# Feed-forward bias as a TensorE product with a row of ones instead of a GpSimd addition

## The chip, the cores and the metric

The kernel runs on one core of one Trainium2 chip. The metric is device time in microseconds for one execution of the whole program; the median of the runs is what is compared.

## The reference

x has 4 x 1024 tokens of 256 channels, in fp32. Six blocks follow one another, each added to the running x:

```python
x = x + 0.5 * L0_ffn(layernorm(x))      # first layer, "ffn1"
x = x + L0_attn(layernorm(x))           # sparse-set attention
x = x + 0.5 * L0_ffn(layernorm(x))      # second layer, "ffn2", same weights
x = x + 0.5 * L1_ffn(layernorm(x))      # mixture of experts with a router
x = x + L1_attn(layernorm(x))           # linear attention
x = x + 0.5 * L1_ffn(layernorm(x))      # mixture of experts again

def L0_ffn(x, kernel, bias, a, b):
    w = simulate_quantize_int4(kernel)
    return (x @ w + bias) + (x @ a) @ b
```

The change concerns the term `bias` of `L0_ffn`, in both of its places. Since weights, the low-rank part and the factor 0.5 are folded into one matrix `s.ffn_w`, and half of the bias is kept in `s.ffn_bias`, a feed-forward layer is: x becomes x + xn · ffn_w + ffn_bias.

## The kernel before

The running x stays in SBUF (`s.x`, printed as `x_res`), as 32 tiles of 128 tokens (partitions) by 256 channels. A group is four tiles; there are eight groups, 0 to 7. Engines are programmed by hand, each with its own list and with semaphores between them. PSUM has eight banks of 512 fp32 columns; `full[bank]` counts what TensorE has filled, `taken[bank]` what another engine has emptied.

**First layer** (`first_ffn`). For each group: VectorE computes statistics and variance (`stats`, `var`), GpSimd the reciprocal root (`rstd`), VectorE the shift (`shifts`, line 265), ScalarE the normalized tiles (`norm`, line 379). TensorE transposes them (`turn`, eight transposes, line 127) into PSUM, ScalarE copies them back to SBUF (`copy`), and TensorE multiplies (`multiply`, line 344): per tile two fp32 products of 128x256, one per half of the 256 input channels, so eight products, which the trace shows as sixteen records. The four results fill two banks; group g uses banks 4 and 5 or 6 and 7, by turns. VectorE adds them to x (`update`, line 273) and takes the statistics for the next stage. Ahead of the update, GpSimd has added the bias to x once ScalarE has normalized it (`bias`, line 234, semaphore `biased`). TensorE's order is: turn 0, turn 1, then multiply g and turn g + 2 for each g. VectorE's order is written out by hand: the statistics of all groups and shifts, with the updates behind them.

Before that, GpSimd writes constants: the identity `s.ident`, the attention's masks and others, one behind the other in a chain, and then comes to `rstd(0)`.

**Second layer** (`ffn_router`). The same steps (transposes line 127, products line 1981, update line 1938, bias line 1913), but behind each update follows the router's front for the same group (`RouterFront`): variance, moments and normalization again on VectorE (`norm`, line 1709), minimum and maximum on VectorE (`extremes`), absolute value and counts on ScalarE (`absolute`, `under`, `count`), transposes of the normalized tiles (`turn_x`, line 1785) and of five statistics (`turn_s`, line 1794) on TensorE, their copies by ScalarE (`copy_s`, line 1763, `copy_x`, line 1756), the hidden layer (`hidden`, lines 1803 and 1804) and the logits (`logits`). TensorE's order in turn i of the loop is turn i+2, multiply i+1, turn_s i−2, turn_x i−1, hidden i−2, logits i−3. All products use banks 2 and 3, so products g+1 wait for `update(g)`. VectorE's order is update i, var i, moments, norm and extremes of i−1, finish i−2. SyncE's queue stores x and the normalized rows of each group to DRAM.

A stage ends with a barrier of all engines.

Of the kernel before, what the change touches and what calls it, by code (L numbers as in the profile page):

```python
# [17 lines left out]
ALU = mybir.AluOpType  # L18
# [7 lines left out]
P = 128  # L26
BATCH, SEQ, C = 4, 1024, 256
TOKENS = BATCH * SEQ
TILES = TOKENS // P
CC = C // P  # L30
GT = 4
# [96 lines left out]
    return ins  # L128


def first_ffn(nc, s, o, w_dram, b_dram, a_dram, lora_b_dram, x_dram):


# [2 lines left out]
    RANK = a_dram.shape[0]  # L136
    w, q = sb("w", [P, CC, C]), sb("q", [P, CC, C])
    aT, lb = sb("aT", [RANK, C]), sb("lb", [RANK, C])
    bias_raw = sb("bias_raw", [P, C])
    amax, top, top_row = sb("amax", [P, 1]), sb("top", [1, 1]), sb("top_row", [1, P])  # L140
    scale, rscale = sb("scale", [P, 1]), sb("rscale", [P, 1])
    mask_f = sb("mask_f", [P, 2 * P])
# [2 lines left out]
    shift = sb("shift", [P, TILES])  # L145
    w_in, lora_in, bias_in = sem("w_in"), sem("lora_in"), sem("bias_in")
    x_in = [sem(f"x_in{g}") for g in range(GROUPS)]
    (zeroed, ident_made, biased, amax_made, amax_turned, top_made, top_turned, lora_done, w_made, bias_made, mask_made,
     mask_turned, mask_taken, pool_chain, const_made, dve, var_made, rstd_made, shifted, normed) = (sem(n) for n in (
         "zeroed", "ident_made", "biased", "amax_made", "amax_turned", "top_made", "top_turned", "lora_done", "w_made",  # L150
         "bias_made", "mask_made", "mask_turned", "mask_taken", "pool_chain", "const_made", "dve", "var_made", "rstd_made", "shifted", "normed"))
    x_view = x_dram.rearrange("(g k p) c -> g p k c", k=GT, p=P)
    banks = Banks(st)
# [13 lines left out]
    with nc.Block(no_gpsimd_drain=True) as block:  # L167
        @block.sync
        def _(sp):
            sp.dma_start(w[:], w_dram.rearrange("(k p) f -> p k f", p=P)).then_inc(w_in, 16)  # L170
            sp.dma_start(aT[:], a_dram).then_inc(lora_in, 16)
            sp.dma_start(lb[:], lora_b_dram).then_inc(lora_in, 16)
            sp.dma_start(s.x[:, 0:GT, :], x_view[0]).then_inc(x_in[0], 16)
            banks.start(sp)
            for g in range(1, GROUPS):
                sp.dma_start(s.x[:, GT * g:GT * g + GT, :], x_view[g]).then_inc(x_in[g], 16)
                if g == 1:
                    sp.dma_start(bias_raw[:], b_dram.rearrange("(o c) -> o c", o=1).broadcast_to([P, C])).then_inc(bias_in, 16)

        @block.gpsimd  # L180
        def _(pool):
            chain = Chain(pool, pool_chain)
            nc.gpsimd.memset(s.mhalf[:], -0.5)
            nc.gpsimd.memset(s.ident[:], 0.0).then_inc(zeroed, 1)
            pool.wait_ge(zeroed, 1)
            nc.gpsimd.affine_select(out=s.ident[:], in_=s.ident[:], compare_op=ALU.not_equal, fill=1.0,
                                    base=0, pattern=[[-1, P]], channel_multiplier=1).then_inc(ident_made, 1)
            chain.link(nc.gpsimd.memset(mask_f[:], 0.0))
# [38 lines left out]
                pool.wait_ge(var_made, n + 1)  # L227
                nc.gpsimd.tensor_tensor(s.rstd[:, sl], s.veps[:, sl], s.mhalf[:, sl], ALU.pow).then_inc(rstd_made, 1)

            def bias(g):  # L230
                pool.wait_ge(normed, g + 1)
                pool.wait_ge(bias_made, 1)
                xg = s.x[:, GT * g:GT * g + GT, :]
                nc.gpsimd.tensor_tensor(xg, xg, s.ffn_bias[:].rearrange("p (o c) -> p o c", o=1)
                                        .broadcast_to([P, GT, C]), ALU.add).then_inc(biased, 1)

            for n in range(3):
                rstd(n)
            bias(0)
            rstd(3)  # L240
            bias(1)
            rstd(4)
            for g in range(2, GROUPS):
                bias(g)
                if g % 2:
                    rstd(len(ARRIVED) + g // 2 - 1)
            rstd(len(VARS) - 1)

        @block.vector
        def _(v):  # L250
# [17 lines left out]
            def update(g):  # L268
                u = u_m[g]
                v.wait_ge(full[u.bank], u.after(0))  # L270
                v.wait_ge(biased, g + 1)
                xg = s.x[:, GT * g:GT * g + GT, :]
                nc.vector.tensor_tensor(xg, xg, s.ps[:, u.bank:u.bank + 2, :].rearrange("p a (h c) -> p (a h) c", c=C),
                                        ALU.add).then_inc(taken[u.bank], 1)
                v.wait_ge(taken[u.bank], u.after(0))
                return tile_stats(nc, s, GT * g)
# [21 lines left out]
            chain.link(stats(0))  # L298
            var(0)
            v.wait_ge(bias_in, 16)  # L300
            nc.vector.tensor_scalar(s.ffn_bias[:], bias_raw[:], 0.5, None, ALU.mult).then_inc(bias_made, 1)
            chain.link(stats(1))
            shifts(0)
            var(1)
# [24 lines left out]
        @block.tensor  # L329
        def _(pe):  # L330
            def turn(g):
                u = u_t[g]
                pe.wait_ge(normed, g + 1)
                pe.wait_ge(taken[u.bank], u.before(0))
                transpose_group(nc, s, u.bank, xn[:, g % 2]).then_inc(full[u.bank], 1)

            def multiply(g):
                u = u_m[g]
                pe.wait_ge(taken[u_t[g].bank], u_t[g].after(0))
                pe.wait_ge(taken[u.bank], u.before(0))  # L340
                for k in range(GT):
                    out = s.ps[:, u.bank + k // 2, (k % 2) * C:(k % 2 + 1) * C]
                    for c in range(CC):
                        mm = nc.tensor.matmul(out, xnT[:, g % 2, c, k * P:(k + 1) * P], s.ffn_w[:, c, :],
                                              start=(c == 0), stop=(c == CC - 1))
                mm.then_inc(full[u.bank], 1)

            pe.wait_ge(ident_made, 1)
            pe.wait_ge(amax_made, 1)
            nc.tensor.transpose(s.ps[0:1, SMALL, 0:P], amax[:], s.ident[:]).then_inc(amax_turned, 1)  # L350
            pe.wait_ge(top_made, 1)
            nc.tensor.transpose(s.ps[:, SMALL, P:P + 1], top_row[:], s.ident[0:1, 0:1]).then_inc(top_turned, 1)
            pe.wait_ge(lora_in, 32)
            for k in range(CC):
                mm = nc.tensor.matmul(s.ps[:, LORA, k * C:(k + 1) * C], aT[:, k * P:(k + 1) * P], lb[:], start=True, stop=True)
            mm.then_inc(lora_done, 1)
            pe.wait_ge(w_made, 1)
            pe.wait_ge(mask_made, 2)
            for half in range(2):
                ins = nc.tensor.transpose(s.ps[:, SMALL, (2 + half) * P:(3 + half) * P], mask_f[:, half * P:(half + 1) * P], s.ident[:])  # L360
            ins.then_inc(mask_turned, 1)
            turn(0)
            turn(1)
            for g in range(GROUPS):
                if g == 1:
                    pe.wait_ge(mask_taken, 1)
                multiply(g)
                if g + 2 < GROUPS:
                    turn(g + 2)
# [1503 lines left out]
def ffn_router(nc, s, name, m):  # L1873
# [4 lines left out]
    shift = st.sb("shift", [P, TILES])  # L1878
    r = RouterFront(nc, st, s, m)
    sem = st.sem  # L1880
    all_var, all_rstd, shifted, normed, biased, dve = (sem(n) for n in ("all_var", "all_rstd", "shifted", "normed", "biased", "dve"))
    banks = Banks(st)
    r.bind(banks)
    full, taken = banks.full, banks.taken
# [15 lines left out]
    with nc.Block(no_gpsimd_drain=True) as block:  # L1900
# [6 lines left out]

        @block.gpsimd
        def _(pool):
            def bias(g):  # L1910
                pool.wait_ge(normed, g + 1)
                xg = s.x[:, GT * g:GT * g + GT, :]
                nc.gpsimd.tensor_tensor(xg, xg, s.ffn_bias[:].rearrange("p (o c) -> p o c", o=1)
                                        .broadcast_to([P, GT, C]), ALU.add).then_inc(biased, 1)

            for n, part in enumerate(PARTLY):
                pool.wait_ge(all_var, n + 1)
                nc.gpsimd.tensor_tensor(s.rstd[:, part], s.veps[:, part], s.mhalf[:, part], ALU.pow).then_inc(all_rstd, 1)
            bias(0)
            bias(1)  # L1920
            for i in range(GROUPS):
                if i + 2 < GROUPS:
                    bias(i + 2)
                r.rstd(pool, i)
                if i >= 1:
                    r.root(pool, i - 1)
            r.root(pool, GROUPS - 1)

        @block.vector
        def _(v):  # L1930
            chain = Chain(v, dve)

            def update(g):
                u = u_m[g]
                v.wait_ge(full[u.bank], u.after(0))
                v.wait_ge(biased, g + 1)
                xg = s.x[:, GT * g:GT * g + GT, :]
                nc.vector.tensor_tensor(xg, xg, s.ps[:, u.bank:u.bank + 2, :].rearrange("p a (h c) -> p (a h) c", c=C),
                                        ALU.add).then_inc(taken[u.bank], 1)
                v.wait_ge(taken[u.bank], u.after(0))  # L1940
                chain.link(tile_stats(nc, s, GT * g))
# [26 lines left out]
        def _(pe):  # L1968
# [6 lines left out]
            def multiply(g):  # L1975
                u = u_m[g]
                pe.wait_ge(taken[u_t[g].bank], u_t[g].after(0))
                pe.wait_ge(taken[u.bank], u.before(0))
                for k in range(GT):
                    for c in range(CC):  # L1980
                        mm = nc.tensor.matmul(s.ps[:, u.bank + k // 2, (k % 2) * C:(k % 2 + 1) * C],
                                              xnT[:, g % 2, c, k * P:(k + 1) * P], s.ffn_w[:, c, :],
                                              start=(c == 0), stop=(c == CC - 1))
                mm.then_inc(full[u.bank], 1)

            for what, g in ORDER:
                if what == "turn":
# [1037 lines left out]
```

## Time and profile before

| | |
|---|---|
| median of 3 runs | 1800.84 us (1800.36 to 1804.57) |
| profiled execution | 1800.5 us |
| its span, first to last instruction | 1798.8 us |
| mean granted TensorE clock | 0.907 of full speed |
| TensorE / VectorE / ScalarE / GpSimd busy | 84% / 54% / 41% / 31% |
| first layer | about 0 to 63 us |
| second layer with the router's front | about 600 to 717 us |

How to read the profile: an engine's busy time is a share of the whole span and hides which engine ends the waits of one stage. A timeline row gives start, duration, engine, line, operation, output and inputs with their shapes, how many records it merges, and in brackets the idle time ahead of it with what ended it. Matmuls are pipelined, so the durations of neighbouring records overlap; from start to start is the better measure. The clock rows give the share of full speed that the throttle granted to TensorE in a stretch.

### The profile page before, as it was taken

To read this page: it belongs to the slowest core of one execution; us is meant where nothing else is said; L and a number is where in the kernel's file an instruction comes from. 1 tells how busy PE (TensorE), PEld (TensorE's weight loads), DVE (VectorE), ACT (ScalarE), POOL (GpSimd) and SP (SyncE) were. 2 spreads that over 40 slices of the span, in tenths; PEclk is the share of its full clock that TensorE was granted. 3 is DMA by queue.
4 is the path that set the end of the run, shared out by engine and by line. 5 is a ranking of instruction groups with operands and counts; after the bars stand their busy time and mean duration, and the time that the engine had idled before them with its cause. 6 is when DMAs were issued, how large, how long until landed. Compare 5 with 4: busy or idle time off the path is not lost. (4 is left out here: it accounts for less than half of the span.)

```text
span 1798.8 us, 26975 instructions
## 1 busy us (share of the span) xinstructions
PE 1506.6 (84%) x9512; PEld 1150.9 (64%) x9512; DVE 968.8 (54%) x2696; ACT 729.0 (41%) x1775; POOL 563.1 (31%) x466
## 2 busy tenths in 40 slices
PE   6899989999998677549999996589995559999994
PEld 5566544555554554439989996355553549899994
DVE  8766677787883597755531111356565754521110
ACT  4222147666666385415323232123433425322331
POOL 6522200000000441221646445222111231637545
PEclk9998989999999898559999998799996569999997
DMA  3042462333300031325879974410113225879974
GB/s 103 18 144 111 119 125 55 78 55 79 55 26 2 19 111 62 146 46 187 229 205 248 257 230 64 129 36 24 47 47 124 76 71 191 231 215 248 265 193 46
DMA packets 113492, 212.10 MB, mean 118 GB/s; under 512 B 20085, under 2 KB 79386, under 8 KB 104154
## 3 DMA queue, kind: packets, MB, share of 16 engines
q1 hardware_dynamic: 87066, 178.93, 31.4%
q0 software_dynamic: 26304, 31.60, 11.5%
q8 instruction: 69, 1.13, 0.3%
q14 instruction: 53, 0.43, 0.1%
HBM read 158.71 MB, written 51.38 MB: 117 GB/s over the span
## 5 line engine op out<-in xcount | busy, mean ns | idle before, releaser
L952 DVE TENSOR_REDUCE attnm_top<-psum 128x1 f32<-128x384 f32 (+3 forms) x384 | 212.9, 597 | 56.7 <-PE psum L1037 52.6
L1174 ACT ACTIVATE attnm_prob<-psum 128x512 f32<-128x512 f32 (+1 forms) x384 | 192.1, 530 | 88.8 <-PE psum L1047 82.2
L2493 DVE SCALAR_TENSOR_TENSOR moe2e_h<-moe2e_gate,psum 128x160 f32<-128x160 f32 x160 | 50.6, 321 | 203.0 <-ACT moe2e_gate L2422 173.4
L2314 POOL DMA_INDIRECT out<-moe2e_y,moe_scatter_i x76 | 118.7, 1562 | 130.9 <-ACT moe2e_y L2448 69.9
L2493 DVE SCALAR_TENSOR_TENSOR moe1e_h<-moe1e_gate,psum 128x160 f32<-128x160 f32 x160 | 50.6, 321 | 202.6 <-ACT moe1e_gate L2422 161.0
L2314 POOL DMA_INDIRECT x_sum<-moe1e_y,moe_scatter_i x76 | 119.1, 1567 | 129.3 <-ACT moe1e_y L2448 71.5
L2369 PE MATMUL psum<-moe2e_xgT,moe_w_up 128*128 128x160 f32 x1024 | 152.4, 304 | 2.4 <-ACT moe2e_xgT L2438 2.4
L2369 PE MATMUL psum<-moe1e_xgT,moe_w_up 128*128 128x160 f32 x1024 | 152.2, 304 | 2.4 <-ACT moe1e_xgT L2438 2.4
L2369 PEld LDWEIGHTS psum<-moe2e_xgT,moe_w_up 128*128 128x128 f32 x1024 | 144.0, 193 | 4.8 <-issue 4.8
L2369 PEld LDWEIGHTS psum<-moe1e_xgT,moe_w_up 128*128 128x128 f32 x1024 | 143.9, 193 | 4.8 <-issue 4.8
L1346 POOL DMA_INDIRECT moe_xg<-xn_rows,moe_gather_i x80 | 84.3, 1054 | 168.3 <-DVE moe_gather_i L1531 102.0
L938 POOL TENSOR_TENSOR attnm_tail_v<-attnm_v_tail,attnm_tail_p 128x256 f32<-128x256 f32 x32 | 19.8, 620 | 343.9 <-PE psum L1089 284.4
L1035 PE MATMUL psum<-attn_mask_ts,ident_bf 128*128 128x128 bf16 x512 | 105.4, 226 | 10.2 <-DVE attnm_top L952 7.8
L1037 PE MATMUL psum<-attnm_k_hat,attnm_q_hat 96*128 96x512 bf16 (+3 forms) x384 | 107.2, 307 | 0.0
L1047 PE MATMUL psum<-attnm_q_hat,attnm_k_hat 99*128 99x512 bf16 (+1 forms) x288 | 98.5, 345 | 1.3 <-ACT attnm_prob L1174 0.6
L2422 ACT ACTIVATE moe1e_gate<-psum 128x160 f32<-128x160 f32 x160 | 47.3, 301 | 104.4 <-PE psum L2369 91.0
L2422 ACT ACTIVATE moe2e_gate<-psum 128x160 f32<-128x160 f32 x160 | 47.4, 301 | 103.8 <-PE psum L2369 91.0
L1035 PEld LDWEIGHTS psum<-attn_mask_ts,ident_bf 128*128 128x128 bf16 x512 | 50.1, 100 | 50.0 <-issue 24.3
L2382 PE MATMUL psum<-moe1e_h,moe_w_down 128*128 128x160 f32 x512 | 80.4, 300 | 2.1 <-ACT moe1e_yT L2430 1.2
L2382 PE MATMUL psum<-moe2e_h,moe_w_down 128*128 128x160 f32 x512 | 80.4, 300 | 2.1 <-ACT moe2e_yT L2430 1.2
L1060 PE MATMUL psum<-attnm_prob,attn_v_aug 128*32 128x512 f32 (+1 forms) x768 | 78.7, 527 | 0.0
L2382 PEld LDWEIGHTS psum<-moe2e_h,moe_w_down 128*128 128x128 f32 x512 | 72.9, 190 | 2.8 <-ACT moe2e_yT L2430 1.6
(407 smaller groups left out, 3246.9 us busy)
## 6 DMA issues: line engine op xcount, KB each, us to landing
moe_w_up<-in_expert_up SPq DMA_DIRECT2D x64, 1024.0 KB
moe_w_down<-in_expert_down SPq DMA_DIRECT2D x64, 512.0 KB
attnm_q_hat<-q_parts SPq DMA_DIRECT2D x72, 128.0 KB, 4.6
moe_a_up<-in_adapter_up SPq DMA_DIRECT2D x32, 256.0 KB
q_parts<-attnf_q_part SPq DMA_DIRECT2D x12, 512.0 KB, 2.8
attnm_k_hat<-k_parts SPq DMA_DIRECT2D x72, 64.0 KB, 2.3
x_res<-in_x SPq DMA_DIRECT2D x8, 512.0 KB, 8.3
v_tails<-attnf_v_tail SPq DMA_DIRECT2D x4, 1024.0 KB, 4.3
```

The source lines that it names most:

```text
L952: nc.vector.tensor_reduce(top[:, n // QUADS % 2, tiles[0]:tiles[-1] + 1, hh:hh + 1], s.ps[:, u.bank, 0:len(tiles) * width].rearrange("p (t ...
L1035: nc.tensor.matmul(out[:, width - P:width], s.identb[:], o.mask_ts[:, tile % 2, :], start=(i == 0), stop=False, skip_group_check=True)
L1037: ins = nc.tensor.matmul(out, q_hat[r][0:MROW, h, tile * P:(tile + 1) * P], k_hat[r][0:MROW, h, 0:width], start=False, stop=True, skip_gro ...
L1047: nc.tensor.matmul(s.ps[:, u.bank, at:GROUP], k_hat[r][0:MROW + NPART, h, j * P:(j + 1) * P], q_hat[r][0:MROW + NPART, h, g * GROUP + at:( ...
L1060: ins = nc.tensor.matmul(s.ps[32 * h:32 * h + 32, u.bank, at:GROUP], o.v_aug[:, first:first + 32], prob[:, i % NPROB, at:GROUP], start=(j ...
L1174: nc.scalar.activation(prob[:, i % NPROB, at:GROUP], s.ps[:, u.bank, at:GROUP], ACT.Exp).then_inc(taken[u.bank], 1)
L1346: pool.indirect_dma_start(self.xg[:, q, k, :], None, self.rows, bass.IndirectOffsetOnAxis(ap=self.gather_i[:, at:at + 1], axis=0), bounds_ ...
L2314: nc.gpsimd.indirect_dma_start(total, bass.IndirectOffsetOnAxis(ap=rows, axis=0), y[:, q, k, :], None, bounds_check=TOKENS + SPARE - 1, oo ...
L2369: ins = nc.tensor.matmul(s.ps[:, u.bank, half * CAP:(half + 1) * CAP], lhsT, xgT[:, q, c, k * CAP:(k + 1) * CAP], start=(c == 0), stop=(c ...
L2382: ins = nc.tensor.matmul(s.ps[:, u.bank, o * CAP:(o + 1) * CAP], lhsT, h[:, n % 2, i, :], start=(i == 0), stop=(i == PAIRS - 1))
L2422: nc.scalar.activation(gate[:, i, :], s.ps[:, u.bank, 0:CAP], ACT.Silu).then_inc(silu, 1)
L2493: nc.vector.scalar_tensor_tensor(out=h[:, n % 2, i, :], in0=gate[:, i, :], scalar=1.0 if i < INTER // P else SCALE_A, in1=s.ps[:, u.bank, ...
```

## The change

GpSimd's additions of the bias and their semaphore `biased` go away in both layers. Each group of products begins, for each of its two banks, with one product over all 512 columns: the stationary operand is column 0 of the identity, broadcast to 128 columns (a row of ones over 127 rows of zeros), the moving one is `s.ffn_bias` read twice. It opens the accumulation, and the other products add to it. `s.ffn_bias` holds the halved bias in partition 0 and zeros below, so GpSimd clears it near the start (ahead of `ident_made`) and VectorE writes one partition. The bias is fetched as one row and not broadcast to 128. TensorE waits once for `bias_made`, behind turn 1.

```diff
+def ffn_products(nc, s, bank, xnT):
+    for a in range(2):
+        nc.tensor.matmul(s.ps[:, bank + a, :].rearrange("p (h c) -> p h c", c=C), s.ident[:, 0:1].broadcast_to([P, P]),
+                         s.ffn_bias[:].rearrange("p (o c) -> p o c", o=1).broadcast_to([P, 2, C]), start=True, stop=False,
+                         skip_group_check=True)
+        for k in range(2 * a, 2 * a + 2):
+            for c in range(CC):
+                mm = nc.tensor.matmul(s.ps[:, bank + a, (k % 2) * C:(k % 2 + 1) * C], xnT[:, c, k * P:(k + 1) * P],
+                                      s.ffn_w[:, c, :], start=False, stop=(c == CC - 1), skip_group_check=True)
+    return mm
...
-    bias_raw = sb("bias_raw", [P, C])
+    bias_raw = sb("bias_raw", [1, C])
...
-                    sp.dma_start(bias_raw[:], b_dram.rearrange("(o c) -> o c", o=1).broadcast_to([P, C])).then_inc(bias_in, 16)
+                    sp.dma_start(bias_raw[:], b_dram.rearrange("(o c) -> o c", o=1)).then_inc(bias_in, 16)
...
-            pool.wait_ge(zeroed, 1)
+            nc.gpsimd.memset(s.ffn_bias[:], 0.0).then_inc(zeroed, 1)
+            pool.wait_ge(zeroed, 2)
...
-            def bias(g):
-                pool.wait_ge(normed, g + 1)
-                pool.wait_ge(bias_made, 1)
-                xg = s.x[:, GT * g:GT * g + GT, :]
-                nc.gpsimd.tensor_tensor(xg, xg, s.ffn_bias[:].rearrange("p (o c) -> p o c", o=1)
-                                        .broadcast_to([P, GT, C]), ALU.add).then_inc(biased, 1)
-
-            for n in range(3):
+            for n in range(len(VARS)):
                 rstd(n)
-            bias(0)
-            rstd(3)
-            bias(1)
-            rstd(4)
-            for g in range(2, GROUPS):
-                bias(g)
-                if g % 2:
-                    rstd(len(ARRIVED) + g // 2 - 1)
-            rstd(len(VARS) - 1)
...
-                v.wait_ge(biased, g + 1)
...
-            nc.vector.tensor_scalar(s.ffn_bias[:], bias_raw[:], 0.5, None, ALU.mult).then_inc(bias_made, 1)
+            v.wait_ge(zeroed, 2)
+            nc.vector.tensor_scalar(s.ffn_bias[0:1, :], bias_raw[:], 0.5, None, ALU.mult).then_inc(bias_made, 1)
...
-                for k in range(GT):
-                    out = s.ps[:, u.bank + k // 2, (k % 2) * C:(k % 2 + 1) * C]
-                    for c in range(CC):
-                        mm = nc.tensor.matmul(out, xnT[:, g % 2, c, k * P:(k + 1) * P], s.ffn_w[:, c, :],
-                                              start=(c == 0), stop=(c == CC - 1))
-                mm.then_inc(full[u.bank], 1)
+                ffn_products(nc, s, u.bank, xnT[:, g % 2]).then_inc(full[u.bank], 1)
...
             turn(0)
             turn(1)
+            pe.wait_ge(bias_made, 1)
```

In `ffn_router` the same is done: `bias` and its calls leave GpSimd's list, `update` no longer waits for `biased`, and `multiply` calls `ffn_products`.

## Rows read from the trace of the kernel before

**Rows 1.** The page: busy time and share of the span by engine.

```profile
PE 1506.6 (84%) x9512; PEld 1150.9 (64%) x9512; DVE 968.8 (54%) x2696; ACT 729.0 (41%) x1775; POOL 563.1 (31%) x466
```

**Rows 2.** Timeline of TensorE, first layer (start us, duration us, what, [idle before]).

```profile
20.06 3.62 PE L344 MATMUL psum<-ffn_w,ffn_xnT 128*128 128x256 f32 x16
...
32.87 5.38 PE L344 MATMUL psum<-ffn_w,ffn_xnT 128*128 128x256 f32 x16 [2.57 <-DVE x_res L273]
38.08 1.04 PE L127 MATMUL psum<-ident,ffn_xn 128*128 128x128 f32 x8
38.96 3.62 PE L344 MATMUL psum<-ffn_w,ffn_xnT 128*128 128x256 f32 x16
42.41 1.04 PE L127 MATMUL psum<-ident,ffn_xn 128*128 128x128 f32 x8
```

**Rows 3.** Timeline of VectorE, first layer.

```profile
20.32 2.30 DVE L265 SCALAR_TENSOR_TENSOR ffn_shift<-mean,rstd 128x8 f32<-128x8 f32 x1
...
31.50 1.22 DVE L273 TENSOR_TENSOR x_res<-x_res,psum 128x1024 f32<-128x1024 f32 x1
...
59.05 1.22 DVE L273 TENSOR_TENSOR x_res<-x_res,psum 128x1024 f32<-128x1024 f32 x1 [0.79 <-PE psum L344]
```

**Rows 4.** Single lines: instructions, duration ns min/median/max, first and last start.

```profile
L265 DVE SCALAR_TENSOR_TENSOR ffn_shift<-mean,rstd x5: 149/1587/2318, 13.4 to 34.1; 128x8 f32<-128x8 f32 x3, 128x4 f32<-128x4 f32 x2
...
L1709 DVE TENSOR_SCALAR ffn_r_xn<-x_res,mean,rstd x32: 400/408/2582, 626.3 to 691.9; 128x256 f32<-128x256 f32 x32
...
L1913 POOL TENSOR_TENSOR x_res<-x_res,ffn_bias x8: 2337/2362/2529, 607.6 to 666.7; 128x1024 f32<-128x1024 f32 x8
```

**Rows 5.** Timeline of TensorE, second layer.

```profile
612.65 4.28 PE L1981 MATMUL psum<-ffn_w,ffn_xnT 128*128 128x256 f32 x16
...
634.71 1.97 PE L127 MATMUL psum<-ident,ffn_xn 128*128 128x128 f32 x8 [5.84 <-ACT ffn_xn L2008]
636.47 4.32 PE L1981 MATMUL psum<-ffn_w,ffn_xnT 128*128 128x256 f32 x16
...
642.41 1.96 PE L1803 MATMUL psum<-ffn_r_xnT,r 128*128 128x512 f32 x4 [0.32 <-ACT ffn_r_statT L1763]
644.30 1.12 PE L1804 MATMUL psum<-ffn_r_statT,r1s 5*128 5x512 f32 x2
...
651.24 0.60 PE L1794 MATMUL psum<-ident,ffn_r_stat 128*5 128x128 f32 x4 [1.34 <-DVE ffn_r_stat L1727]
...
653.38 1.95 PE L1803 MATMUL psum<-ffn_r_xnT,r 128*128 128x512 f32 x4 [0.67 <-ACT ffn_r_statT L1763]
...
664.03 1.96 PE L1803 MATMUL psum<-ffn_r_xnT,r 128*128 128x512 f32 x4 [0.96 <-ACT ffn_r_statT L1763]
...
674.59 1.96 PE L1803 MATMUL psum<-ffn_r_xnT,r 128*128 128x512 f32 x4 [0.88 <-ACT ffn_r_statT L1763]
...
690.46 1.02 PE L1794 MATMUL psum<-ident,ffn_r_stat 128*5 128x128 f32 x4 [2.94 <-DVE ffn_r_stat L1727]
```

**Rows 6.** Timeline of VectorE, second layer.

```profile
634.28 3.41 DVE L1709 TENSOR_SCALAR ffn_r_xn<-x_res,mean,rstd 128x256 f32<-128x256 f32 x4
...
682.18 1.22 DVE L1938 TENSOR_TENSOR x_res<-x_res,psum 128x1024 f32<-128x1024 f32 x1 [1.51 <-PE psum L1981]
```

**Rows 7.** TensorE in the attention stage: a timeline row, then weight loads and products of line 689.

```profile
80.04 7.03 PE L689 MATMUL psum<-attnf_tailT,attnf_w 128*128 128x512 f32 x16
...
L689 PEld LDWEIGHTS psum<-attnf_tailT,attnf_w x64: 190/190/193, 79.9 to 190.9; 128*128 128x128 f32 x64
L689 PE MATMUL psum<-attnf_tailT,attnf_w x64: 592/592/595, 80.0 to 191.3; 128*128 128x512 f32 x64
```

**Rows 8.** Timeline of GpSimd at the start.

```profile
1.55 0.30 POOL L188 MEMSET ffn_mask_f<- 128x256 f32 x1
...
12.28 1.05 POOL L228 TENSOR_TENSOR rstd<-var_eps,minus_half 128x4 f32<-128x4 f32 x1
```

**Rows 9.** A stretch of the second layer: length, busy us (instructions) by engine, PEclk, DMA.

```profile
630.00:640.00 10.00, 5.29 (x22) 4.77 (x23) 9.72 (x26) 7.85 (x18) 5.12 (x3) 0.66 0.33 110
```

## Prediction: what it does to the time

> **What bounds the kernel now.** I read the page first, for the engines' shares [rows 1]: TensorE is busy 84% of the span, but that is a mean over stages, and the change touches only the two feed-forward stages (0 to 63 us and 600 to 717 us). So the views that decide are the timelines of single engines in those two stretches, with what each idle time waited for.
>
> First layer. From the third group of tiles on TensorE has no gap: batch of products, eight transposes, batch of products [rows 2]. A batch takes 42.41 − 38.96 = 3.45 us of its time, a set of transposes 38.96 − 38.08 = 0.88 us. The one real wait is the 2.57 us ahead of the third batch (32.87), ended by VectorE: `update(0)` has to empty the bank pair first, and it came at 31.50 [rows 3] because VectorE was late. VectorE's `shifts` at 20.32 took 2.30 us. It is one of five small operations of line 265 whose shortest takes 0.15 us and whose longest 2.32 us [rows 4]: GpSimd's bias addition began at that moment, and it takes 2.36 us, as all of them in the second layer do too [rows 4]. At the end VectorE waits for TensorE (0.79 us ahead of the update at 59.05), so the stage ends with TensorE.
>
> Second layer. In its loop TensorE does, per group, transposes, products, the router's turns, its hidden layer and its logits; the hidden layer's products come every 10.6 us (664.03, 674.59) [rows 5]. TensorE's waits are small, one or two per turn of the loop: 0.32, 1.34, 0.67, 0.96 and 0.88 us [rows 5]. All but the 1.34 are ended by ScalarE's copy of the statistics, the 1.34 by VectorE. Before that, in the ramp, the path goes to and fro: products 0, `update(0)`, products 1, `update(1)`, the router's norm on VectorE, ScalarE's `absolute` (which waits for it), `norm(4)`, the transposes at 634.71, products 3. Here too GpSimd holds VectorE up: the router's normalizations of line 1709 take 0.41 us in the median and 2.58 us at the longest [rows 4], and the four at 634.28 together 3.41 us [rows 6] where four medians would be 1.6. The last batch ends just ahead of `update(7)` at 682.18, which waited 1.51 us for it [rows 6]; behind it comes VectorE's and ScalarE's tail, with TensorE idle 2.94 us ahead of 690.46 for VectorE [rows 5]. Nothing in that tail is edited.
>
> **What the change removes.** Sixteen additions on GpSimd of 2.36 us each, 38 us of an engine that sets no end here. What they cost others is VectorE's stalls: 2.15 us (at 20.32), 2.17 us (the longest) and part of a third in the first layer, and four of about 2.1 us in the second. VectorE's relief helps only where VectorE ends a wait of TensorE: the 2.57 us once, the 1.34 us once.
>
> The Trainium skill's page "SBUF — State Buffer" (section "SBUF: two separate sides") says that a VectorE operation with two SBUF inputs or in its two-port mode and a GpSimd operation exclude each other for a whole instruction; the trace agrees, with 2.30 us against 0.15 us and 2.58 us against 0.41 us [rows 4].
>
> **What it adds: the price of a product with the row of ones.** Each group gets two fp32 products of 128x512. An fp32 product is two records in the trace. No row has a broadcast column as the stationary operand; the nearest are sixteen 128x512 fp32 records back to back at 80.04, 7.03 us with the 0.59 us of the last one [rows 7]: (7.03 − 0.59)/15 = 0.429 us per record, so 4 × 0.43 = 1.72 us per group. Each weight load takes 0.19 us [rows 7] and lies under the record ahead of it. Bounds: below, the products' own sixteen 256-column records in 3.45 us give 0.216 us each, so 0.431 us for 512 columns, and nothing is to be had there; above, the pair of 512-column records at 644.30, whose operand is 5 rows high, takes 1.12 us [rows 5], which less the 0.59 us of a lone record [rows 7] leaves 0.53 us from one to the next, or 2.1 us per group. I take 1.72, as here all operands are 128 rows high.
>
> The Trainium skill's page "TensorE: Matmul & The Clock Gate" (section "Part 3: Packing small matmuls — row/col tiling") says that a weight load overlaps running products only where the row groups differ. By that rule each of the four records would show its 0.19 us; the sixteen records in 7.03 us leave no room for it, so the row decides against it here, and it is kept as a rival.
>
> **First layer, sum.** TensorE from the first batch on, with no waits: group 0 and group 1 take 3.45 + 1.72 + 0.88 = 6.05 us each, so the third batch could start 12.10 us after 20.06, at 32.16, against 32.87: −0.71. `update(0)` must be done by then. It ended at 32.72; with two stalls gone (4.32 us) it ends at 28.4, so TensorE no longer waits. (If the relief failed to come, the batch would start at 32.9: +0.7.) The third batch took 38.08 − 32.87 = 5.21 us, slower at its start behind the wait (5.38 us long against 3.62 [rows 2]); without the wait it is 5.17: −0.04. Groups 3 to 7: 5 × 1.72 = +8.60. ScalarE needs about 3 us per group, VectorE under 4, both under the new 6.05. Start: GpSimd gets one more memset of 128x256, 0.30 us by the row at 1.55 [rows 8], ahead of a chain of constants that ends right when `rstd(0)` starts (12.28, one step behind the other), and that in turn gates `shifts(0)` and the first normalization: +0.30. The wait on `bias_made` is met at 12 us, long before the first batch at 20 us. The bias DMA of one row instead of 128 lies off every path. First layer: −0.71 − 0.04 + 8.60 + 0.30 = **+8.15 us**.
>
> **Second layer, sum.** On the path lie products 0, 1 and 3 to 7; those of group 2 are hidden, since VectorE is still on the router's extremes when they end. 7 × 1.72 = +12.04. Taken back: TensorE's five waits, each shorter than 1.72 us, behind which the later TensorE now arrives after its partner: 0.32 + 1.34 + 0.67 + 0.96 + 0.88 = −4.17. For this ScalarE must have the statistics copied when TensorE is through the router's transposes. Its row of work was done 0.96 us after TensorE got there; now TensorE comes 1.72 us later, and the copy itself hides behind the eight transposes. VectorE's loop shortens by 2.1 us while the period grows to about 11.4, so it ends nothing. The clock: the first batch takes 4.28 us against 3.62 in the first layer [rows 2, 5], and the fourth 4.32, behind transposes that followed an idle 5.84 us [rows 5]; the granted clock of 630 to 640 us is 0.66 of full speed, so both levels, 1.2 and 2.4 GHz, occur in it [rows 9]. I let the same stretch of time be slow as now. Second layer: **+7.87 us**.
>
> Total +16.0 us. The profiled execution took 1800.5 us (span 1798.8), so it would take 1816.5; the median of the runs is 1800.84, 0.3 above it, which gives **1816.9 us**. Everything behind the two stages shifts as it is.
>
> **The rivals.**
> - *The waits stay* (0.14). ScalarE's copy of the statistics has to wait for its transposes, which are themselves behind the longer batch; if that handshake, and not the arrival, makes the 0.32 to 1.34 us, they remain and only the columns add: 16.0 + 4.2 = +20.2, 1821.1 us. For it: all but one of the waits name this copy. Against: the copy is shorter than the eight transposes that run beside it.
> - *The loads show* (0.05), 4 × 0.19 us more for 15 groups: +11.4 on top, 1828.3 us. Against it the sixteen records; for it only that the stationary operand is of a kind no row shows.
> - *A denser TensorE keeps its clock* (0.08). The slow parts of products 0 and 3 (0.7 us each) and of their transposes (1.97 us at 634.71 against 1.04 us [rows 2, 5], so 0.9 us each) fall away: −3.2, 1813.7 us. Against: the idle time ahead of them (5.84 us at 634.71) stays about as long.
> - *VectorE and GpSimd set the pace* (0.03), the other side: if the stalls, not the columns, ruled both loops, their 4.3 us and 4 × 2.1 us would come back and the added columns would lie in TensorE's idle time: −12.7, 1788 us. This decides from the point at which TensorE waits over 1.72 us per group for VectorE. It does so once in the first layer (2.57) and never in the second (1.34).
> - *Nothing measurable* (0.04): columns and returned waits cancel. That needs 1.72 us of wait in every group; of the second layer's loops one has 2.0 and the others 0.9 or less, and the first layer has none after the third group.
>
> **How the numbers follow.** My own case has 0.66, with 1814.5 to 1819.5 as its range (memset, clock and copy, each under 1 us, and 15 × 0.1 for the switch of operand). The range reaches down to the clock's case and up past the waits' case and the upper bound of a record (15 × 0.38 = 5.7, 1822.6): 1812.5 to 1822.5, which leaves out the loads' rival, the two near or below zero, and a part of the tails. Within 0.3% (5.4 us) is about what a measurement of this kernel can't tell from no change. Slower 0.93, same 0.04, faster 0.03.
>
> **What the changed profile would show.** The third batch of the first layer starts near 32.5 with no wait for VectorE; batches follow at 6.05 us; `update(7)` comes near 67 instead of 59.05. The 128x8 `shifts` are all at 0.16 us and the router's normalizations of 0.41 us each all near that. In the second layer the loop's period is 11.4 us, the statistics waits are gone, `update(7)` comes about 16 us later than 682.18. The two products take 0.43 us per record. I am wrong if the records take 0.6, if the waits on ScalarE survive, or if anything behind the stages moves by other than the shift.

## The result: slower by about 1%, and the profile after

The changed kernel took 1821.3 us (median of 4 runs, 1818.5 to 1823.3) against 1802.4 us before (median of 4 runs beside it): a ratio of 1.0107 with a 95% interval of 1.0092 to 1.0122, so +19.3 us (16.6 to 22.0) where +16.1 was forecast. Run again later it gave 1.0086 (1.0069 to 1.0104), +15.5 us (12.4 to 18.8). The forecast lies between the two: the first interval misses it by half a microsecond, the second holds it. The 1821.3 us lie inside the stated range of 1812.5 to 1822.5 us, but above the 1814.5 to 1819.5 us of the prediction's own case.

The profiled execution has a span of 1819.5 us, 20.7 more than before. Timeline of TensorE in the first layer, answering to [rows 2]; line 135 is the product with the row of ones, line 140 the others (each twice per batch):

```profile
20.30 1.02 PE L135 MATMUL psum<-ffn_bias,ident 128*128 128x512 f32 x2
21.16 1.89 PE L140 MATMUL psum<-ffn_w,ffn_xnT 128*128 128x256 f32 x8
...
32.40 1.02 PE L135 MATMUL psum<-ffn_bias,ident 128*128 128x512 f32 x2
...
38.44 1.02 PE L135 MATMUL psum<-ffn_bias,ident 128*128 128x512 f32 x2
```

Two records and then the next work take 21.16 − 20.30 = 0.86 us, 0.43 per record. The third batch starts at 32.40 with no wait behind it in brackets; the next at 38.44, 6.04 us later. The shifts of VectorE [rows 4] and its updates [rows 3]:

```profile
L264 DVE SCALAR_TENSOR_TENSOR ffn_shift<-mean,rstd x5: 142/163/169, 13.7 to 30.0; 128x8 f32<-128x8 f32 x3, 128x4 f32<-128x4 f32 x2
```

```profile
27.45 1.21 DVE L271 TENSOR_TENSOR x_res<-x_res,psum 128x1024 f32<-128x1024 f32 x1
...
67.12 1.22 DVE L271 TENSOR_TENSOR x_res<-x_res,psum 128x1024 f32<-128x1024 f32 x1 [2.51 <-PE psum L140]
```

No shift takes over 0.17 us, `update(0)` comes at 27.45 instead of 31.50 and waits for nobody, and `update(7)` at 67.12 instead of 59.05, held by TensorE. In the second layer TensorE shows, beside [rows 5]:

```profile
623.62 1.91 PE L135 MATMUL psum<-ffn_bias,ident 128*128 128x512 f32 x2
625.32 3.14 PE L140 MATMUL psum<-ffn_w,ffn_xnT 128*128 128x256 f32 x8
628.30 1.02 PE L135 MATMUL psum<-ffn_bias,ident 128*128 128x512 f32 x2
...
630.89 1.04 PE L127 MATMUL psum<-ident,ffn_xn 128*128 128x128 f32 x8
...
652.30 1.92 PE L135 MATMUL psum<-ffn_bias,ident 128*128 128x512 f32 x2
...
658.89 0.60 PE L1789 MATMUL psum<-ident,ffn_r_stat 128*5 128x128 f32 x4
...
670.86 1.96 PE L1798 MATMUL psum<-ffn_r_xnT,r 128*128 128x512 f32 x4
...
682.26 1.96 PE L1798 MATMUL psum<-ffn_r_xnT,r 128*128 128x512 f32 x4
```

The hidden layer's rows come 11.40 us apart and carry no wait in brackets any more. What was not forecast is at the top: the pair at 623.62 takes 1.70 us to the next work instead of 0.86, and so does the one at 652.30. The first batch takes 630.89 − 623.62 = 7.27 us, the fourth 658.89 − 652.30 = 6.59. The granted clock of the first stretch (PEclk, the third number from the end, with the columns of [rows 9]):

```profile
620.00:631.00 11.00, 9.15 (x30) 6.77 (x31) 0.00 (x0) 4.78 (x9) 0.00 (x0) 0.64 0.00 0
```

The router's normalizations, and the last update of the stage [rows 6]:

```profile
L1704 DVE TENSOR_SCALAR ffn_r_xn<-x_res,mean,rstd x32: 403/407/416, 642.2 to 712.7; 128x256 f32<-128x256 f32 x32
```

```profile
702.96 1.22 DVE L1922 TENSOR_TENSOR x_res<-x_res,psum 128x1024 f32<-128x1024 f32 x1 [2.35 <-PE psum L140]
```

The longest of 32 is 0.42 us (2.58 before). `update(7)` comes 20.8 us later than before: 8.07 from the first layer, 9.83 inside the second, and 2.88 from the attention stage between them, where nothing was changed. So the spans are told apart by stage below. Each number is a difference of the starts of two rows in one profiled execution: the first layer ends with its last update, the attention stage with the second layer's first transposes, the second layer with its last update. The medians and ratios are of all executions of a kernel; each ratio is to the kernel before run beside it, whose median lay between 1802.2 and 1804.3 us. The kernels of the lower rows are explained in the next section; no_products leaves the bias out of the computation.

| kernel | first layer, us | attention | second layer | rest | median, us | ratio to before, 95% |
|---|---|---|---|---|---|---|
| before | 59.05 | 546.8 | 76.3 | 1116.6 | 1802.2 to 1804.3 | |
| changed | 67.12 | 549.7 | 86.2 | 1116.5 | 1821.3 | 1.0107 (1.0092, 1.0122) |
| whole | 67.40 | 546.2 | 84.0 | 1117.9 | 1819.7 | 1.0086 (1.0069, 1.0104) |
| first_only | 67.51 | 550.1 | 78.2 | 1115.8 | 1809.6 | 1.0037 (1.0023, 1.0051) |
| second_only | 59.17 | 544.6 | 85.7 | 1119.5 | 1812.5 | 1.0049 (1.0034, 1.0064) |
| no_products | 53.24 | 550.2 | 76.9 | 1116.7 | 1798.2 | 0.9970 (0.9956, 0.9984) |
| double | 80.67 | 549.6 | 97.5 | 1116.9 | 1845.0 | 1.0225 (1.0208, 1.0243) |
| reorder | 56.25 | 552.6 | 76.5 | 1117.1 | 1800.1 | 0.9989 (0.9979, 0.9999) |
| early | 64.60 | 550.1 | 78.4 | 1115.3 | 1810.4 | 1.0057 (1.0038, 1.0076) |
| bf16 | 56.54 | 550.0 | 78.2 | 1115.5 | 1801.6 | 1.0003 (0.9992, 1.0015) |
| spend | 68.16 | 549.5 | 84.4 | 1118.1 | 1822.4 | 1.0116 (1.0098, 1.0134) |
| warm | 67.59 | 545.9 | 81.0 | 1117.5 | 1815.0 | 1.0058 (1.0043, 1.0073) |
| mixed | 57.87 | 547.8 | 74.2 | 1119.8 | 1799.2 | 0.9971 (0.9959, 0.9983) |

### The profile page after: what moved, and what is told of

Read it like the earlier page. It is cut to its first block and busy times, and to the rows that moved or that the text cites. A ratio compares the mean times of both kernels' runs of the same rounds, so it can differ in the third digit from the quotient of the medians.

```text
span 1819.5 us, 27065 instructions
## 1 busy us (share of the span) xinstructions
PE 1536.2 (84%) x9576; PEld 1163.9 (64%) x9576; DVE 953.0 (52%) x2696; ACT 729.7 (40%) x1775; POOL 526.4 (29%) x451
## 5 line engine op out<-in xcount | busy, mean ns | idle before, releaser
L2361 PEld LDWEIGHTS psum<-moe1e_h,moe_w_down 128*128 128x128 f32 x512 | 72.9, 190 | 2.8 <-ACT moe1e_yT L2409 1.6
```

What stands on the lines that cost most here:

```text
L2361: ins = nc.tensor.matmul(s.ps[:, u.bank, o * CAP:(o + 1) * CAP], lhsT, h[:, n % 2, i, :], start=(i == 0), stop=(i == PAIRS - 1))
```

## The experiments

**One layer at a time: first_only and second_only.** The change in one layer, the other as before (the bias stays on all partitions, of which the column of the identity takes row 0).

```diff
 # first_only
-    nc.vector.tensor_scalar(s.ffn_bias[0:1, :], bias_raw[:], 0.5, ...)
+    nc.vector.tensor_scalar(s.ffn_bias[:], bias_raw[:], 0.5, ...)
 # ffn_router: bias(g) on GpSimd and v.wait_ge(biased, g + 1) as in the kernel before
```

> The change in the first layer alone; the second layer adds its bias on GpSimd as before. Theory (TensorE's columns set the price, in each layer for itself): the forecast's term of the first layer, +8.1 us, which the profile of the changed kernel shows as 59.05 to 67.12 us at the last update. Rival (the surplus over the forecast comes from the first layer's neighbourhood, the attention stage behind it): +11 us, the attention stage again 2.9 us longer in the profile and in the median of the runs.

> The change in the second layer alone; the first layer as before. Theory: +7.9 us by the forecast's term plus about 2 us more, because the columns of products 0 and 3 fall into low-clock stretches and cost 1.7 us a pair of records there instead of 0.86, so +9.9 us. Rival (the surplus is the luck of one profile): +7.9 us or less. The two single kernels should add up to the whole change, about 18 us.

Measured: +0.37% (about 6.7 us) and +0.49% (8.8 us), together 15.5 us where 18 were expected (each interval is about 2.6 us to either side, so 18 is not excluded). In the profiles it is +8.5 us for the first layer and +9.4 us for the second. The attention stage took 550.1 us in the one and 544.6 us in the other. So each layer pays for itself, and the rival of an attention stage that suffers falls: no_products and reorder, below, have long attention stages (550.2 and 552.6 us) without a single bias product, and the changed kernel run once more has a short one (546.2 us). The comparison of spans had taken 2.9 us of that spread for a cost. Whether the surplus of the second layer comes from the columns or is the luck of an execution, second_only can't tell, as +9.4 us lies between the two; the table further down can.

**The products alone: no_products and double.**

```diff
 # no_products (the bias is left out)
-        nc.tensor.matmul(s.ps[:, bank + a, :]..., s.ident[:, 0:1].broadcast_to([P, P]), s.ffn_bias..., start=True, stop=False)
 #   (the first product of each part of a bank opens the accumulation instead)
 # double
+        nc.tensor.matmul(s.ps[:, bank + a, :]..., s.ident[:, 0:1].broadcast_to([P, P]), s.ffn_bias..., start=True, stop=False)
```

> The changed kernel without its sixteen pairs of bias products, so the bias is left out of both layers; GpSimd adds nothing either. Theory (the columns are the whole loss, the relief of VectorE is small): faster than before by 5 to 7 us, of which 4 to 5.6 in the first layer (the third batch starts at 29.0 instead of 32.9 us and keeps its clock) and about 1.5 in the second. Rival (GpSimd's additions set the pace): faster than before by 12 us or more. Rival (the relief is worth nothing): equal to before.

> The changed kernel with each bias product issued twice, the second overwriting the first, so the result is the same. Theory (TensorE is the pace, 0.43 us per record at the high clock): 16 groups x 1.72 us = 27.5 us over the changed kernel, less 1.7 for group 2 of the second layer, more where the clock is low: 26 to 30 us, so +44 to +49 us over before. Rival (part of the added columns lies in waits of TensorE): under 20 us over the changed kernel.

Measured: without products 0.30% (5.4 us) faster than before, nearly all in the first layer (53.24 against 59.05; the third batch starts at 28.74). Twice the products: 23.7 us over the changed kernel by the medians, 13.55 and 11.36 us in the two layers. The first is 8 × 1.69, close to the 1.72 of the sum; the second is 7 × 1.62. The expected 26 to 30 us were missed from below, by the medians (23.7) as by the two layers of the profile (24.9). The rivals fall: taking GpSimd out returns 5 us and neither 12 nor nothing, and of the 27.5 us of columns 24.9 show in the layers' lengths.

**What GpSimd's additions cost: reorder and spend.** In reorder rstd(3) comes ahead of bias(0), and rstd(4) ahead of bias(1).

```diff
 # reorder, on the kernel before, first layer
-            for n in range(3):
+            for n in range(4):
                 rstd(n)
             bias(0)
-            rstd(3)
-            bias(1)
             rstd(4)
+            bias(1)
 # spend, on the changed kernel, in both layers at the old places
+                nc.gpsimd.tensor_tensor(spare[:], spare[:], s.ffn_bias..., ALU.add)
```

> The kernel before, with one step of GpSimd's list moved in the first layer: rstd(3) ahead of bias(0). No bias product. Theory (the only harm of GpSimd's additions in the first layer is that the first two hold up two shifts of VectorE, and the third batch of products with them): third batch at 28.7 to 29.5 us instead of 32.9 and at the full clock, last update at about 53.5 instead of 59.05: 4 to 5.6 us faster than before, nearly all that leaving the bias out gave (5.0). Rival (any GpSimd addition beside the loop costs): less than 2 us faster, with other shifts held up in place of these.

> The changed kernel with GpSimd's sixteen additions kept, on a scratch tile that nothing reads, at their old places. Theory (with the products in, VectorE's relief is worth only the 0.7 us of the third batch's wait): 0.5 to 2 us slower than the changed kernel, the shifts at 20 and 25 us and the normalizations back at 2.3 and 3.4 us, the loop's period of 11.4 us unchanged. Rival (relief carries the result): 5 us or more slower.

Measured: reorder gained 2.8 us in the first layer (56.25), where 4 to 5.6 were expected, and 0.1% in time (0.9979 to 0.9999). Timeline of VectorE of reorder:

```profile
20.34 0.17 DVE L264 SCALAR_TENSOR_TENSOR ffn_shift<-mean,rstd 128x8 f32<-128x8 f32 x1
...
24.70 2.32 DVE L264 SCALAR_TENSOR_TENSOR ffn_shift<-mean,rstd 128x8 f32<-128x8 f32 x1 [0.44 <-POOL rstd L228]
```

and of its GpSimd:

```profile
24.63 2.37 POOL L234 TENSOR_TENSOR x_res<-x_res,ffn_bias 128x1024 f32<-128x1024 f32 x1
```

The first shift is free; the second runs into the moved addition, which starts 0.07 us ahead of it, and the third batch starts at 30.73. So both sides of the expectation hold in part: the stalls do cost, and others come in their place. A GpSimd operation queued right behind the `rstd` on which VectorE's next two-input operation waits starts first here and holds VectorE for its whole length. That whichever of the two starts first keeps the other out until it is done is what the Trainium skill's page "SBUF — State Buffer" (section "SBUF: two separate sides") says, and the 2.32 us beside 2.37 us agree. Spend was 0.1% above the changed kernel, which the intervals can't tell from nothing. Its profile shows the stalls back with the products in place (2.30 us at 20.77), the third batch at 33.36 instead of 32.40, the last update of the first layer 1.0 us later, and the hidden layer's rows still 11.40 us apart (669.99, 681.39). By the profile the relief of VectorE is worth 1 us in the first layer, as expected, and the rival of 5 us or more falls.

**Where the second layer's surplus sits: early and warm.**

```diff
 # early, second layer (in the first: group 0's pair ahead of turn(0))
+                    if g - 1 in (0, 3):
+                        pe.wait_ge(taken[u_m[g - 1].bank], u_m[g - 1].before(0))
+                        bias_products(nc, s, u_m[g - 1].bank)
                     turn(g)
 # warm, second layer: an idle fp32 product per bank, overwritten afterwards
+                    if g in (1, 4):
+                        pe.wait_ge(taken[u_m[g - 1].bank], u_m[g - 1].before(0))
+                        warm(nc, s, u_m[g - 1].bank)
                     turn(g)
```

> The changed kernel with the bias products of group 0 issued ahead of turn(0) in the first layer, and those of groups 0 and 3 ahead of turn(1) and turn(4) in the second, into idle time of TensorE. Theory (product pairs behind an idle time cost 1.7 to 3.4 us of path each, as they run at the low clock): last update of the first layer 1.7 us earlier (67.1 to 65.4), second layer 86.2 to about 81 us, together 6 to 7 us faster than the changed kernel. Rival (the clock rises at a time of its own, so the others slow down in their place): 1.7 + 2 x 1.7 = 5 us or less.

> The changed kernel with two idle products of 512 columns, overwritten afterwards, put ahead of turn(1) and turn(4) of the second layer, where TensorE waits 3.1 and 5.0 us. Every bias product stays where it is. Theory (the second layer lost its surplus over the forecast to the low clock under products 0 and 3): second layer 81 to 83 us instead of 86.2, products 0 in 5.2 us instead of 7.3. Rival (it is the columns on the path that early removed, and the clock has no part): second layer 85 to 86 us.

Measured: early took 2.5 and 7.7 us off the two layers and came out at 1.0057. That is more than the 1.7 and 5 us expected of it, and it can't tell columns from clock: it takes three pairs off the path, and the transposes behind the moved pairs also run faster (1.10 us ahead of batch 0 instead of 1.97). Warm can: it leaves every bias product on the path and took 5.2 us off the second layer (81.0 against 86.2; 3.0 against whole, the changed kernel's second profile). TensorE in warm:

```profile
615.29 3.52 PE L149 MATMUL psum<-ffn_w,ident 128*128 128x512 f32 x4
618.64 1.04 PE L127 MATMUL psum<-ident,ffn_xn 128*128 128x128 f32 x8
619.52 1.02 PE L135 MATMUL psum<-ffn_bias,ident 128*128 128x512 f32 x2
...
624.69 1.04 PE L127 MATMUL psum<-ident,ffn_xn 128*128 128x128 f32 x8
```

The idle products run at the low clock ahead of the transposes; the transposes then take 1.04 us instead of 1.97, and the first batch 624.69 − 619.52 = 5.17 us instead of 7.27. That is 3.45 + 1.72, a batch wholly at the full clock. So what the changed kernel's second layer took beyond the forecast is low clock under batches 0 and 3.

Whether the added columns make that stretch longer, the other profiles show. The table has batches 0 and 3 of the second layer from their first record to the next work, and in brackets what that is above a batch at full clock (3.45 us, with the fp32 products 5.17).

| kernel | bias in the second layer | batch 0, us | batch 3, us | second layer less both excesses |
|---|---|---|---|---|
| before | GpSimd | 4.12 (0.67) | 4.15 (0.70) | 74.95 |
| reorder | GpSimd | 4.30 (0.85) | 4.25 (0.80) | 74.88 |
| first_only | GpSimd | 5.45 (2.00) | 4.83 (1.38) | 74.84 |
| no_products | left out | 5.22 (1.77) | 4.71 (1.26) | 73.84 |
| changed | fp32 product | 7.27 (2.10) | 6.59 (1.42) | 82.63 |
| whole | fp32 product | 5.81 (0.64) | 5.85 (0.68) | 82.63 |
| second_only | fp32 product | 6.96 (1.79) | 6.43 (1.26) | 82.62 |

For first_only, whose second layer is that of before:

```profile
624.45 5.62 PE L1976 MATMUL psum<-ffn_w,ffn_xnT 128*128 128x256 f32 x16
629.90 1.04 PE L127 MATMUL psum<-ident,ffn_xn 128*128 128x128 f32 x8
```

The excess of batch 0 runs from 0.67 to 2.00 us without a bias product and from 0.64 to 2.10 us with one (0.47 in spend), and the changed kernel shows 0.64 and 2.10 in two executions. So the columns show no part in it, and the low clock differs from one execution to the next. The surplus was the luck of the two profiles compared, the rival named for second_only. With the excesses taken out the change costs the second layer 82.63 − 74.9 = 7.7 us, in three profiles against three.

**A cheaper product: bf16, and mixed.** The bias in three bf16 parts, each the rounding of what the ones above it left, in rows 0, 64 and 96; ones at these rows in a bf16 column; GpSimd makes the parts once.

```diff
-        nc.tensor.matmul(..., s.ident[:, 0:1].broadcast_to([P, P]), s.ffn_bias...)
+        nc.tensor.matmul(..., s.pick_rows[:].broadcast_to([P, P]), s.bias_parts...)
 # mixed: and warm's idle products ahead of turn(0) in the first layer, turn(1) and turn(4) in the second
```

> The changed kernel with the bias as three bf16 parts (high, middle, low) in rows 0, 64 and 96 and ones in a bf16 column of those rows: the same sum in one bf16 product of 512 columns per bank instead of one fp32 product, in both layers. Theory (the price is columns times passes): each bank's product is one record of 0.22 us instead of two of 0.43, so 0.43 us per group instead of 1.72; last update of the first layer at 53.3 + 8 x 0.43 = 56.7 plus what the parts delay GpSimd's rstd, 57 to 58; second layer 77 to 79 us; in all within 3 us of before. Rival (switching operand type costs TensorE a drain): 0.5 us more per bank, 16 us over before like the changed kernel.

> bf16 with the idle products of warm in the second layer, and the same ahead of turn(0) in the first. Theory (both savings add up): last update of the first layer at 56.0, second layer 73.5 to 75.5 us instead of 76.3 to 78.2, in all 5 to 7 us (0.3 to 0.4%) faster than before. Rival (in the loop ScalarE's copy of the statistics takes over, so that only the ramp gains): 2 to 3 us faster, within what can be told.

TensorE in bf16, first layer:

```profile
24.78 0.38 PE L135 MATMUL psum<-bias_parts,pick_rows 128*128 128x512 bf16 x1
24.99 1.89 PE L140 MATMUL psum<-ffn_w,ffn_xnT 128*128 128x256 f32 x8
```

One record and 0.21 us per bank instead of two and 0.86; no drain shows between the types. It is level with before (1.0003), 18.7 us under the changed kernel by the difference of the ratios, and 15 us under its second run. Mixed adds the idle products and is 0.29% (5.2 us; 3.1 to 7.4) faster than before, the best version here with the full computation. Its profile shows 3.3 us of that in the two layers (57.9 and 74.2 us), so the rival of 2 to 3 us is not ruled out by it. In the first layer the idle products did nothing good: TensorE was idle for 2.98 us between them and the first transposes, which took 1.97 us as ever, and batch 0 took 5.05 us against 3.88 in bf16.

The last experiment ran the changed kernel unaltered beside these two.

> The changed kernel once more, unaltered, beside warm and mixed. Theory (the attention stage, whose code is the same in all, takes 544.6 to 552.6 us by the profile's execution, and the comparison of profiles took that in): the two feed-forward stages come out at +8.1 and +7.5 to +9.8 us again, the attention stage anywhere in its range, the ratio at 1.0085 to 1.0105. Rival (the bias products slow the attention stage): attention 549.7 us or more and the ratio over 1.0107.

The first layer gave 67.40, the second 84.0, the attention stage 546.2, and the ratio of 1.0086 is that of the theory; the rival of slowed attention falls. Here the low clock ended earlier under the first batch:

```profile
620.36 1.67 PE L135 MATMUL psum<-ffn_bias,ident 128*128 128x512 f32 x2
621.86 1.89 PE L140 MATMUL psum<-ffn_w,ffn_xnT 128*128 128x256 f32 x8
```

The batch took 626.17 − 620.36 = 5.81 us where the forecast had 5.84, and that stage is 7.6 us over before where it had 7.9.

## Why the prediction was right, point by point

- **Price of a product**: 0.43 us per record forecast and measured; double gives 1.69 us per group in the first layer for the forecast 1.72. The loads stayed hidden: two records and the next work in 0.86 us leave no room for two loads of 0.19. The rule on loads and row groups that the prediction took from the Trainium skill's page "TensorE: Matmul & The Clock Gate" (section "Part 3: Packing small matmuls — row/col tiling") does not hold for these products; the measurement decides.
- **First layer**: +8.15 forecast, +8.07 in the profile (8.35 and 8.46 in whole and first_only). Third batch at 32.5 forecast, 32.40 measured; end of `update(0)` at 28.4, measured 28.66; the memset's 0.30 us shows as 0.24 at the first batch (20.30 against 20.06).
- **Second layer**: period 11.4, measured 11.40; TensorE's five waits gone, so the rival in which they stay falls. "I let the same stretch of time be slow as now" missed in the first profile: batches 0 and 3 were to take 4.12 + 1.72 = 5.84 and 4.15 + 1.72 = 5.87 us and took 7.27 and 6.59, +2.15 together, and the layer came out at +9.83 instead of +7.87. In whole they took 5.81 and 5.85 us, and the layer came out at +7.6. The assumption holds as far as the change goes (+7.7 without the low clock); that the stretch is the same in every execution it took for granted, and it is not.
- **The rival "a denser TensorE keeps its clock"** did not come: the idle times ahead of both batches remain (3.07 and 4.99 us), and the transposes behind them take 1.97 us as before. Warm shows what filling them gives.
- **VectorE's relief**: small, as forecast; no_products puts all of it at 5.4 us, most of which the changed kernel can't use since TensorE then sets the pace. In the first layer a part of these 5.4 us was low clock: the third batch of before took 5.21 us behind its wait of 2.57 us, and 3.53 us in no_products, with no wait.
- **"Everything behind the two stages shifts as it is"** failed for the attention stage between the layers, +2.9 us in the profile. Thirteen profiles of the same code there run from 544.6 to 552.6 us. A stretch of 60 us of it, from 11 us after the last update of the first layer, shows in before and in the changed kernel:

```profile
70.00:130.00 60.00, 56.96 (x220) 36.40 (x219) 48.88 (x59) 16.97 (x32) 23.73 (x12) 0.99 0.27 95
```

```profile
78.00:138.00 60.00, 56.99 (x199) 34.51 (x198) 47.91 (x58) 15.70 (x29) 21.07 (x11) 0.91 0.21 79
```

  The same busy time, 21 matmul records fewer, the clock at 0.91 against 0.99. The thirteen profiles fall into two groups by it. At 0.99 the attention stage takes 544.6 to 547.8 us (before, whole, second_only, warm, mixed), at 0.91 it takes 549.5 to 552.6 us (the other eight, no_products and reorder among them). The changed kernel is in both groups, so this goes with the execution and not with the change. They part at the same work behind the same wait, shown for before and then for the changed kernel:

```profile
96.74 3.67 PE L689 MATMUL psum<-attnf_setT,attnf_w 128*128 128x512 f32 x8 [2.76 <-DVE attnf_prod L666]
```

```profile
104.38 5.37 PE L684 MATMUL psum<-attnf_setT,attnf_w 128*128 128x512 f32 x8 [2.75 <-DVE attnf_prod L661]
```

  That batch takes 3.67 us in all five profiles of the first group and 5.37 us in all eight of the second, behind waits of 2.75 to 2.77 us (2.90 in mixed, which is of the first). What decides whether such a wait is followed by the low clock was not tried and stays open.
- **The number**: two accidents of the profiles compared, 2.15 us of low clock in the second layer and 2.88 us in the attention stage, are what they show beyond the forecast: 20.78 − 2.15 − 2.88 = 15.75 us for the 16.0 of the sum. That the median of 1821.3 us lies next to the 1821.1 us of the rival "the waits stay" is chance, as the waits are gone. The forecast was also counted from a median of 1800.84 us for the kernel before, which was 1802.4 us in the runs beside the changed kernel.

Before ran from 1797.8 to 1810.8 us over the whole study, which is more than any one step of the sum. That this spread has the same origin is likely but not shown, as no kernel has more than two profiles.

## What to carry to other kernels

Moving an elementwise addition from an idle engine to the one that sets the pace costs its columns, less the waits of that engine which they fill: here 1.72 us of TensorE per group, less 4.2 us of waits in the whole second layer, for 2.36 us of GpSimd per group that cost others only VectorE's stalls (5.4 us in all). If a bias does go through TensorE, split it into bf16 parts stacked along the contraction: one record instead of two of twice the length. Put columns that depend on nothing into TensorE's idle time right ahead of a ramp; in the second layer they were free and brought the clock up for what followed, while 3 us ahead of the ramp, in the first layer of mixed, they did not. And take a surplus of a few microseconds in one profile for a cost of the change only after a second profile of the same kernel shows it too.

## What the runs showed of the hardware

- A 128x512 product in bf16 between fp32 products of the same bank costs 0.21 us and no switch; in fp32 it is two records of 0.43 us, and 0.85 each at the low clock.
- Behind the same idle time of 3.07 us the low clock cost batch 0 of the second layer between 0.47 and 2.10 us, with a bias product or without, and the changed kernel alone showed 0.64 and 2.10. With the idle time filled (warm) it cost nothing: 7.27, 5.81 and 5.17 us for the same batch.
- The attention stage, unchanged, varied by 8 us between executions, with the granted clock of a 60 us stretch at 0.99 or 0.91. A comparison of two profiles over 1800 us is uncertain by that much, while the same two profiles compared stage by stage gave the first layer's cost to 0.1 us (8.07 us for 8.15; 8.35 in whole).
